# First expert layer: plain stores of its result tiles, and indirect gathers of each token's two rows by the recurrence behind it

## The edit

Result tiles of the first expert layer are stored by SyncE as they are, one plain transfer a tile, into a new DRAM tensor `y_slots` with 71 x 128 rows. `place_i`, the row of each pair of token and choice in that order, is kept for the recurrence. GpSimd then gathers, with one indirect transfer for each 128 tokens and choice: four of them ahead of the end of the expert layer, four at the start of the recurrence, and eight for each later chunk. The two choices of a chunk have semaphores of their own. Some memsets of the recurrence come later. The second expert layer keeps its scatters. The core of the diff (left out are passed arguments, the allocation of `place_i` and `y_slots`, and the semaphore made a pair):

```diff
@@ -1097,18 +1095,14 @@
                     sp.wait_ge(h_in_psum, 2 * UNROLL)
                     sp.dma_start(home[:, 0:width(B_WEIGHTS)], d["b_weights"]).then_inc(rec_loaded, 16)
                     sp.dma_start(home[:, width(B_WEIGHTS):REC_COLUMNS], d["b_shapes"]).then_inc(rec_loaded, 16)
+                    for n in range(NTILES):
+                        sp.wait_ge(ys_ready, n + 1)
+                        sp.dma_start(y_rows[n * P:(n + 1) * P, :], ys[:, n % SLOTS, :]).then_inc(ys_stored[n % SLOTS], 16)
 
                 for s in used:
                     sp.sem_clear(s)
                 for u in range(SLOTS):
                     sp.wait_ge(ys_stored[u], 16 * len(range(u, NTILES, SLOTS)))
-                if out is None:
-                    for h in range(2):
-                        for s, tile in enumerate(returned_rows(home)):
-                            sp.dma_start(tile[:, 2 * h:2 * h + 2, :],
-                                         y_rows[s * TOKENS:(s + 1) * TOKENS, :].rearrange("(p i) c -> p i c", p=P)[:, 2 * h:2 * h + 2, :]) \
-                                .then_inc(first_rows[h], 16)
-
                 def store_out(n):
                     tiles = slice(n * UNROLL, (n + 1) * UNROLL)
                     sp.wait_ge(x_added, (UNROLL + 1) * (n + 1))
@@ -1145,7 +1139,7 @@
 
                 pool.wait_ge(route_step, FROM_ROW)
                 pool.wait_ge(xn_stored, 16 * STEPS)
-                for n in range(NTILES + SCATTER_LAG):
+                for n in range(NTILES + (SCATTER_LAG if out is not None else 0)):
                     if n < NTILES:
                         if n >= SLOTS:
                             pool.wait_ge(xst_in_psum, n - SLOTS + 1)
@@ -1153,12 +1147,20 @@
                                                 bass.IndirectOffsetOnAxis(ap=from_row[:, n:n + 1], axis=0)) \
                             .then_inc(xs_loaded[n % SLOTS], 16)
                     m = n - SCATTER_LAG
-                    if m == 0:
+                    if m == 0 and out is not None:
                         pool.wait_ge(route_step, TO_ROW)
-                    if m >= 0:
+                    if m >= 0 and out is not None:
                         pool.wait_ge(ys_ready, m + 1)
                         pool.indirect_dma_start(y_rows[:], bass.IndirectOffsetOnAxis(ap=to_row[:, m:m + 1], axis=0),
                                                 ys[:, m % SLOTS, :], None).then_inc(ys_stored[m % SLOTS], 16)
+                if out is None:
+
+                    for u in range(SLOTS):
+                        pool.wait_ge(ys_stored[u], 16 * len(range(u, NTILES, SLOTS)))
+                    for s, tile in enumerate(returned_rows(home)):
+                        for i in range(2):
+                            pool.indirect_dma_start(tile[:, i, :], None, y_rows[:], slot_of_choice(place_i, s, i)) \
+                                .then_inc(first_rows[0], 16)
 
             @block.scalar
             def _(act):
@@ -1672,6 +1674,11 @@
     return [home[:, REC_COLUMNS + s * 4 * C:REC_COLUMNS + (s + 1) * 4 * C].rearrange("p (i c) -> p i c", i=4) for s in range(TOPK)]
 
 
+def slot_of_choice(place_i, s, i):
+    column = s * TILES + i
+    return bass.IndirectOffsetOnAxis(ap=place_i[:, column:column + 1].bitcast(mybir.dt.uint32), axis=0)
+
+
 def columns_of(constants):
     return {n: slice(width(constants[:i]), width(constants[:i + 1])) for i, (n, _) in enumerate(constants)}
 
@@ -1896,16 +1903,10 @@
 
                 for s in used:
                     sp.sem_clear(s)
-                for c in range(1, CHUNKS):
-
-                    sp.wait_ge(xt_in_psum, c)
-                    sp.wait_ge(ys_added, c * 2 * CT)
-                    for s, tile in enumerate((xn, second_y)):
-                        sp.dma_start(tile, y_rows[s * TOKENS:(s + 1) * TOKENS, :].rearrange("(p i) c -> p i c", p=P)
-                                     [:, c * CT:(c + 1) * CT, :]).then_inc(ys_loaded, 16)
-                sp.wait_ge(ys_loaded, (CHUNKS - 1) * 32)
+                for s in range(TOPK):
+                    sp.wait_ge(ys_loaded[s], (CHUNKS - 1) * 16 * CT)
                 for h in range(2):
-                    sp.wait_ge(first_rows[h], 32)
+                    sp.wait_ge(first_rows[h], 64)
                 sp.wait_ge(rec_loaded, 32)
 
             @block.gpsimd
@@ -1913,6 +1914,10 @@
                 pool.memset(expo[:], -0.5).then_inc(first_constants, 1)
                 pool.memset(no_token[:], 0.0).then_inc(first_constants, 1)
                 pool.wait_ge(first_constants, 2)
+                for s, tile in enumerate((xn, second_y)):
+                    for i in range(2, 4):
+                        pool.indirect_dma_start(tile[:, i, :], None, y_slots[:], slot_of_choice(place_i, s, i)) \
+                            .then_inc(first_rows[1], 16)
 
                 def rstd_of_first(h):
                     own = slice(h * CT // 2, (h + 1) * CT // 2)
@@ -1941,6 +1946,16 @@
                         pool.memset(first, 0.0).then_inc(carried, 1)
                     else:
                         pool.tensor_copy(first, state[:, :, :, SPC:SPC + 1]).then_inc(carried, 1)
+
+                def gather_ys(c, s):
+                    if s == 0:
+                        pool.wait_ge(xt_in_psum, c)
+                    else:
+                        pool.wait_ge(ys_added, c * 2 * CT)
+                    tile = (xn, second_y)[s]
+                    for i in range(CT):
+                        pool.indirect_dma_start(tile[:, i, :], None, y_slots[:], slot_of_choice(place_i, s, c * CT + i)) \
+                            .then_inc(ys_loaded[s], 16)
 
                 near_y = fours(y_near)
                 pairs = near_23[:].rearrange("p k b i -> p (k b) i")
@@ -1971,6 +1986,15 @@
                         sum_y(n - 1)
                     if now:
                         carry(n)
+                    if n + 2 < CHUNKS and n >= -1:
+                        gather_ys(n + 2, 0)
+                    if n + 2 < CHUNKS and n >= 0:
+                        gather_ys(n + 2, 1)
+                    if n == -1:
+                        pool.memset(eps[:], EPS).then_inc(zeroed, 1)
+                        pool.memset(v_heads[:], 0.0).then_inc(zeroed, 1)
+                        pool.memset(k_12[:], 0.0).then_inc(zeroed, 1)
+                        pool.memset(s_mult[:], 0.0).then_inc(zeroed, 1)
                     if ahead:
                         add_token(n + 1, K_0, mixed["k"], 0)
                         add_token(n + 1, V_0, mixed["v"], 0)
@@ -1989,11 +2013,9 @@
                     if n == -2:
                         rstd_of_first(0)
                         rstd_of_first(1)
-                        pool.memset(eps[:], EPS).then_inc(zeroed, 1)
-                        pool.memset(v_heads[:], 0.0).then_inc(zeroed, 1)
-                        pool.memset(k_12[:], 0.0).then_inc(zeroed, 1)
-                        pool.memset(s_mult[:], 0.0).then_inc(zeroed, 1)
                     elif n + 2 < CHUNKS:
+                        if n == -1:
+                            gather_ys(1, 1)
                         rstd_of(n + 2)
 
             @block.scalar
@@ -2836,8 +2858,8 @@
 
                 def add_ys(c, part):
 
-                    if part == 0:
-                        dve.wait_ge(ys_loaded, c * 32)
+                    if part % 2 == 0:
+                        dve.wait_ge(ys_loaded[part // 2], c * 16 * CT)
                     tile = (xn, second_y)[part // 2]
                     for i in range(part % 2 * CT // 2, (part % 2 + 1) * CT // 2):
                         own = x[:, c * CT + i, :]
@@ -2854,7 +2876,7 @@
                 def first_half(h):
 
                     half = range(h * CT // 2, (h + 1) * CT // 2)
-                    dve.wait_ge(first_rows[h], 32)
+                    dve.wait_ge(first_rows[h], 64)
                     for s, tile in enumerate((xn, second_y)):
                         for i in half:
                             if s > 0:
@@ -3110,11 +3134,11 @@
             with ExitStack() as of_retention:
                 first = []
                 retention(nc, of_retention, first, d, x, x_loaded, x_stats, w_split, home, ident)
-                experts(nc, of_experts, experts1, first, d, x, x_stats, w_split, "ffn1", xn_rows, y_rows, *moves["ffn1"], home,
-                        weight, rec_loaded, first_rows, ident)
-            recurrence(nc, ctx, [], experts1, d, x, x_stats, y_rows, home, weight, rec_loaded, first_rows, ident)
+                experts(nc, of_experts, experts1, first, d, x, x_stats, w_split, "ffn1", xn_rows, y_slots, *moves["ffn1"], home,
+                        weight, rec_loaded, first_rows, ident, place_i)
+            recurrence(nc, ctx, [], experts1, d, x, x_stats, y_slots, home, weight, rec_loaded, first_rows, ident, place_i)
         experts(nc, ctx, [], [], d, x, x_stats, w_split, "ffn2", xn_rows, y_rows, *moves["ffn2"], home, weight, rec_loaded,
-                first_rows, ident, out=out)
```

(12 more changed lines are left out.)

## What the kernel has to compute

```python
def _moe(x, Wg, bg, w1, w2):          # E = 8 experts, K = 2 choices
    t = x.reshape(-1, D)
    logits = t @ Wg.T + bg
    probs = jax.nn.softmax(logits, axis=-1)
    topw, topi = jax.lax.top_k(probs, K)
    topw = topw / jnp.sum(topw, axis=-1, keepdims=True)
    combine = jnp.sum(jax.nn.one_hot(topi, E, dtype=t.dtype) * topw[..., None], axis=1)
    def body(acc, packed):
        w1e, w2e, ce = packed
        h = t @ w1e.T
        gate, up = jnp.split(h, 2, axis=-1)
        a = jax.nn.silu(gate) * up
        o = a @ w2e.T
        return (acc + ce[:, None] * o, None)
    out, _ = jax.lax.scan(body, jnp.zeros_like(t), (w1, w2, combine.T))
    return out.reshape(B, S, D)
...
x = x + attn_a(layernorm(x))
x = x + moe(layernorm(x))
x = x + rwkv6(layernorm(x))
x = x + moe(layernorm(x))
```

## Where the time went without the edit

| | |
|---|---|
| median of 3 runs | 1302.68 us (1301.31 to 1306.71) |
| profiled execution | 1303.01 us, span 1301.2 us |
| mean granted TensorE clock | 0.941 |
| PE busy | 1118.5 us (86%) |
| DVE busy | 848.7 us (65%) |
| ACT busy | 610.1 us (47%) |
| POOL busy | 599.2 us (46%) |
| POOL, 142 gathers of both expert layers | 138.6 us |
| POOL, 142 scatters of both expert layers | 140.3 us |

### Profiler output for the unedited kernel

One profiled execution on the slowest core, in us unless ns is written; L12 is line 12 of the kernel. 1 busy time (PEld: TensorE's weight loads), 2 busy tenths in 40 slices (PEclk: granted clock), 3 DMA queues, 4 the chain that ended last, 5 costly groups with the idle time before them and its releaser, 6 DMA issues. The chain is left out here.

```text
span 1301.2 us, 36135 instructions
## 1 busy us (share of the span) xinstructions
PE 1118.5 (86%) x14378; PEld 829.3 (64%) x14378; DVE 848.7 (65%) x1837; ACT 610.1 (47%) x1297; POOL 599.2 (46%) x604
## 2 busy tenths in 40 slices
PE   6999999874999997879898989889886738999960
PEld 4778887653888887545555555555555427888860
DVE  4676766677455555576878868687663584555537
ACT  4666666352333332254664837466462523333324
POOL 4556555222577774515235151523411215777750
PEclk9999999986999998999999989999997978999995
DMA  8342320068433332100010001000000493333338
GB/s 298 129 157 85 112 83 34 1 224 314 163 104 102 102 104 92 33 33 7 31 35 3 34 4 34 5 33 3 3 2 3 158 339 120 104 102 103 105 115 345
DMA packets 50688, 125.54 MB, mean 96 GB/s; under 512 B 7649, under 2 KB 26849, under 8 KB 47713
## 3 DMA queue, kind: packets, MB, share of 16 engines
q1 hardware_dynamic: 36896, 86.00, 18.5%
q0 software_dynamic: 13632, 37.24, 9.0%
HBM read 79.44 MB, written 43.78 MB: 95 GB/s over the span
## 5 line engine op out<-in xcount | busy, mean ns | idle before, releaser
L1152 POOL DMA_INDIRECT ffn_xs<-xn_rows,ffn_from_row x142 | 138.6, 976 | 109.7 <-DVE ffn_second_y_at L1568 67.0
L1160 POOL DMA_INDIRECT y_rows<-ffn_ys,ffn_to_row x142 | 140.3, 988 | 70.2 <-DVE ffn_ys L1614 37.3
L1596 DVE TENSOR_TENSOR ffn_act_in<-ffn_silu_g,ffn_ps_h 128x256 f32<-128x256 f32 x142 | 59.8, 421 | 157.7 <-ACT ffn_silu_g L1209 157.7
L1327 PE MATMUL ffn_ps_h<-ffn_w_high,ffn_xst 128*128 x568 | 158.4, 401 | 0.8 <-issue 0.8
L1209 ACT ACTIVATE ffn_silu_g<-ffn_ps_h 128x256 f32<-128x256 f32 x142 | 54.5, 384 | 221.8 <-PE ffn_ps_h L1327 221.8
L1348 PE MATMUL ffn_ps_o<-ffn_w,ffn_act_t 128*128 x852 | 134.5, 294 | 0.0
L1348 PEld LDWEIGHTS ffn_ps_o<-ffn_w,ffn_act_t 128*128 128x128 f32 x852 | 110.0, 189 | 0.2
L1933 POOL TENSOR_TENSOR rec_mixed_k<-rec_mixed_k,rec_xnt 128x512 f32<-128x512 f32 x16 | 17.4, 1091 | 195.0 <-DVE rec_mixed_k L2739 195.0
L1327 PEld LDWEIGHTS ffn_ps_h<-ffn_w_high,ffn_xst 128*128 128x128 f32 x568 | 97.9, 190 | 13.7 <-issue 1.3
L725 DVE TENSOR_TENSOR ret_probs<-ret_score,ret_causal 128x2048 f32<-128x2048 f32 x32 | 73.3, 2292 | 31.3 <-PE ret_score L572 31.3
L1327 PE MATMUL ffn_ps_h<-ffn_w_low,ffn_xst 128*128 x284 | 89.6, 397 | 0.0
(11 more groups left out here) (365 smaller groups left out, 2853.9 us busy)
## 6 DMA issues: line engine op xcount, KB each, us to landing
home<-y_rows SPq DMA_DIRECT2D x30, 512.0 KB, 4.9
w_split<-home SPq DMA_DIRECT2D x24, 512.0 KB, 3.8
ffn_w_high<-w_split SPq DMA_DIRECT2D x8, 1024.0 KB, 8.6
ffn_w_low<-w_split SPq DMA_DIRECT2D x8, 1024.0 KB, 11.2
ffn_w<-w_split SPq DMA_DIRECT2D x8, 1024.0 KB, 13.2
home<-in_f_w SPq DMA_DIRECT2D x12, 512.0 KB, 5.7
xn_rows<-home SPq DMA_DIRECT2D x12, 512.0 KB, 10.8
out<-x SPq DMA_DIRECT2D x8, 512.0 KB, 5.7
```

The lines of the kernel that those rows point to most:

```text
L1152: pool.indirect_dma_start(xs[:, n % SLOTS, :], None, xn_rows[:], bass.IndirectOffsetOnAxis(ap=from_row[:, n:n + 1], axis=0)) \
L1160: pool.indirect_dma_start(y_rows[:], bass.IndirectOffsetOnAxis(ap=to_row[:, m:m + 1], axis=0), ys[:, m % SLOTS, :], None).then_inc(ys_stor ...
L1327: mm = pe.matmul(ps_h[:, u % 2, :], one_pass(xst[:, n % 3, part, k, :]), one_pass(w1[w_part][k][:, bass.ds(e, E_COLUMNS)]), start=(part + ...
L1596: dve.tensor_tensor(act_in[:, n % 3, :], silu_g[:, u % 2, :], ps_h[:, u % 2, FF:2 * FF], ALU.mult) \
```

## A guess before measuring

It took the gathers GpSimd issues one after another behind the expert loop to set the loss: 3.9 + 7.0 + 6.0 = 17 us, from 1302.7 to about 1319 us. Range: 8 times in 10 between 1308 and 1327 us.

## On the chip

New time over old: 1.0206, so slower.

The change makes the kernel slower: 1330.55 us (median of 8 runs, 1327.33 to 1332.99) against 1302.89 us for the kernel before beside it, a ratio of 1.0206 with a 95% interval of 1.0188 to 1.0223, or 27.7 us. The slowdown is clear of the scatter; whether it is more or less than 2% is not, since the interval holds 1.02. The profiled execution took 1333.76 us with a span of 1331.8 us, 30.6 us more than the span before. It was the slowest of its kernel, 3.2 us above the median, so the differences of the table come out somewhat larger than the 27.7 us.

The account below looks back on a forecast made before the run.

Parts of the forecast that it names:

- The loop gains nothing from losing 71 scatters.: First expert loop: TensorE waits only 1.2 us for gathered rows, so removing GpSimd's scatters gains nothing there by itself.
- the two transfers a tile secretly paced the loop: Rival, first expert loop: 0.2 us on each of 71 tiles come back (14 us), giving 1295 us; faster had chance 0.06.
- The start of the recurrence is 3.9 us later.: Behind the expert loop: eight gathers in a row, last landing at 521.3, second root at 525.0 instead of 521.06 us.
- Chunk 1's second choice, gathered behind GpSimd's additions, costs 7.0 us.: Chunk 1: four gathers after additions ending at 550.26 land by 556.7; root at 561.2 instead of 554.17 us.
- Each later chunk is 1.5 us late and two thirds of it go through, 6 us in all.: Later chunks: gathers land at 622.7, VectorE wants them at 621.15; 1.5 us six times, 6 us let through.
- GpSimd's long waits hide the rest.: Recurrence: the remaining gathers fit into GpSimd's long waits and add nothing to the 17 us.

## Review

### Why the prediction was wrong: direction and place right, the hand-over missed and the later chunks sized at a third

The forecast was 1319 us with a range up to 1327; the kernel took 1330.55 us, 27.7 us more than the 1302.89 before, where 16 had been forecast, and 3.6 us beyond the range.

The main cause of the loss: the result rows of the first expert layer are now fetched by indirect gathers that GpSimd issues one after another, 0.95 us each and 0.30 between, at places where engines that work in order wait for them. With plain transfers in place of all these gathers and the new stores kept (so that the recurrence gets rows of other tokens, in the same amount of work), the kernel took 1302.41 us, just what the kernel before took beside it (ratio 1.0007, 0.9985 to 1.0029). Keeping every gather and only moving three things in their order gave 20.5 us back on one chip, 1315.06 against 1335.51 us: the first four gathers behind the hand-over between the layers, four gathers of chunk 1 ahead of GpSimd's additions, and VectorE's first additions some 9 us later in each chunk.

Two instructions of GpSimd serve as marks below: the root, its first step from the variances of a chunk (or half of one) to its normalised rows, and the carried state, the state from which a chunk starts. In the profiled executions the carried state of chunk 6 came 32.2 us later, which is the sum of three steps: 8.5 us at the start (3.9 forecast), 6.5 at chunk 1 (7.0 forecast) and 17.2 in the six chunks from the carried state of chunk 0 to that of chunk 6 (6 forecast). The first and the third failed.

Step by step:

- *The loop gains nothing from losing 71 scatters.* Right. TensorE had waited 1.2 us for gathered rows in the whole loop. The last result was copied 1.6 us earlier, and with plain transfers behind it the kernel ended where it had ended before. GpSimd's 87.2 us of waits for TensorE are what its freed time turned into. That the two transfers a tile secretly paced the loop, which would have given 1295 us, is refuted by the same kernel.
- *The start of the recurrence is 3.9 us later.* The step failed: it was 8.5 us (root of chunk 0's second half, the second root, at 529.6 instead of 521.1 us). The sum let the gathers of the first half run straight on into those of the second with 0.7 us between. In fact the hand-over of all engines waits for GpSimd's drain, the instruction that ends its part of the layer, and that ended 6.2 us behind the last gather. VectorE's first addition at 518.79 us was released by that hand-over. With the first four gathers moved behind it, the hand-over came at 508.8 us and the second root 5.0 us earlier, at 524.6, with all eight gathers in a row; the forecast of 525.0 would have fitted that kernel. The drain took 7.05 us there as well, but it began at 472.3 us, with the last gather of the loop, where nothing waited for it. Before, the drain ended about when SyncE had issued its plain loads and hardly showed.
- *Chunk 1's second choice, gathered behind GpSimd's additions, costs 7.0 us.* Right in size: another 6.5 us (569.2 instead of 554.2 us, less the 8.5 already lost), with VectorE standing 6.1 us for those rows. The way was as forecast too: GpSimd's additions ended at 557.95 us, the rows were used 6.7 us behind that and the root followed 4.5 us later (6.4 and 4.5 forecast; the 556.7 us of the forecast's sum should read 556.6). With these gathers ahead of the additions the wait went and 4.2 us of the stretch came back. What the sum left out is a second wait behind it: ScalarE normalises chunk 1 ahead of its next copy, and TensorE waits 6.7 us for that copy, where it had waited 1.3. That wait alone did not make chunk 0 longer, though: with it back at 1.3 us the stretch from the carried state of chunk 0 to that of chunk 1 still took 62.3 us, against 62.1 in the changed kernel and 57.6 before.
- *Each later chunk is 1.5 us late and two thirds of it go through, 6 us in all.* The step failed, and it was mis-sized most: 6 us forecast, 17.2 measured. VectorE stood 2.7 us at the gathered rows of every chunk, not 1.5: the first gather lasted 1.53 us beside VectorE's work, and the rows were usable 2.8 us behind the start of the last. And little was absorbed: of VectorE's 16.3 us in all TensorE stood 15.0 behind VectorE's mixed input, where it had stood 1.9 before, so four fifths went through and not two thirds. In two chunks at the full granted clock, 1.00, this is 57.8 and 57.7 us instead of 56.0 and 55.6, and one at 0.94 both times took 61.0 instead of 59.1, so about 2 us each. The other three grew by more: the stretch from chunk 0 to chunk 1 by 4.5 us, at a granted clock of 0.89 instead of 0.97, one by 4.2, at 0.94 instead of 1.00, and the last by 2.8, at 0.97 instead of 1.00. The chunk with 4.2 us took 59.0 us at 0.94 instead of 57.4 at 1.00 with plain transfers too, so part of its loss need not be the gathers'. With only VectorE's first additions moved back, the six together took 10.7 us less; the one from chunk 0 to chunk 1 took 59.0 us then, and 56.4 with all three things moved. What else makes up its 4.5 us was not separated.
- *GpSimd's long waits hide the rest.* Right: the second four gathers of a chunk end near 648 us, and its next addition waits for VectorE until 661.

A gather of 128 KB in the recurrence took 2.7 us at least and 3.0 at the median from issue to landing, where the forecast had taken 2.55 us from a scatter and the load behind it. That a transfer of GpSimd costs a time of its own, however small, is also what the Trainium skill's page "DMA: Bandwidth & Descriptors" states in its section "Anatomy of one DMA — SWDGE (gpsimd) path": about 2.0 us of setup and completion for each, and the bytes on top. By that figure a gather of 128 KB would take about 2.3 us, an estimate from the page; the trace agrees in kind, with more.

What stays open: the edit at the boundary and the one for chunk 1 left the ratio where it was (1.0207 and 1.0222, against 1.0206), with intervals 5 to 7 us wide. So they are shown by their traces and by the three edits together, and not by their own times. How much of the remaining 11 us is the granted clock of single chunks was not separated.

### What to carry to other kernels

Here the move of a data-dependent access from the store to the load did not make it cheaper: it took it from a loop where nobody waited for it to places where somebody does. Before such a move, list for each load when its buffer comes free, when the first consumer asks, and how many transfers one engine must issue in between (here the fourth gather began 4.7 us after the buffer came free and its rows were usable 2.8 us later, 7.5 us, where 4.8 us were to be had). Where the consumer works in order, its wait passes on to the engine that needs its next result, as TensorE's 15.0 us behind VectorE's 16.3; moving the waiting instruction back gave back 10.7 us of the recurrence here.

### What the runs showed of the hardware

GpSimd's drain at the end of the expert layer took 9.8 us in the changed kernel, beginning while gathers were still being issued, and ended 6.2 us behind the last of them; before, it took 6.57 us and ended 3.7 us behind the last scatter. The drains of ScalarE, TensorE and VectorE took 0.25, 0.64 and 0.46 us. In the kernels without the four gathers ahead of the hand-over it took 7.0 us and ended 5.9 us behind the last gather of the loop, some 30 us ahead of the hand-over and off the path. A gather just issued is not needed for a long one: at the end of the recurrence it took 7.5 us in the changed kernel, though the last of that block's 60 gathers lay over 150 us back, and 2.58 us before, when the block had none. What GpSimd does in that time no run shows.

An indirect gather of 128 rows of 1 KB took GpSimd 0.94 to 0.96 us where VectorE was idle all the while, and up to 2.23 us in the recurrence beside VectorE's work; a mean of 1.22 us over 56. VectorE's work does not always lengthen it: in the kernel with the three edits gathers with VectorE busy throughout took 0.94 us as well. No run separates what of VectorE's work does it.
